# Bias rows, mask columns, causal patterns and residual adds of a decoder layer: other engines, another order

## The chip, the cores and the metric

The kernel runs on the 8 cores of one Trainium2 chip, the same program on each, every core with 2 of the 16 batch elements. The time is the device time in microseconds of the slowest core. There is no communication between cores.

## The reference

One decoder layer, fp32, on x of shape (16, 128, 256), 16 heads of width 16, layer norm behind each residual add:

```python
x = _layernorm(x + attn(x))          # attn: own layer norm (g, b), Q, K, V with biases, causal, Wo, bo
x = _layernorm(x + xattn(x, ctx, mask))   # rmsnorm, keys/values from ctx, masked keys, sigmoid gate * out
x = _layernorm(x + ffn(x))           # router top 2 of 8 experts (gelu, 64 wide) + a shared expert
```

In attention, scores above the diagonal are set to minus infinity ahead of the softmax; in cross attention the masked keys are, and a row with no valid key gives zero. The feed-forward part computes all experts and weights them with the router's two shares.

## The kernel before

Each engine has its own written-out list of calls, and semaphores tie them together. b is the batch element of the core (0 or 1), n is the attention (0 own, 1 cross). All matrices of one element are one 128-row tile.

SyncE issues all loads in one order (`load`, L190): x[0], Wq, x[1], Wk, Wv, context, the context weights (`wb[:, 2:4]`), the mask rows broadcast to 128 partitions, the mask columns, `wo_a`, the three bias rows broadcast to 128 partitions (`row_bc`), then the rest. ScalarE issues one small load, `vecs`.

TensorE starts with twelve bf16 products of 512 columns on constants (`keep_clock`, L686), then `causal_a(0)` (L738), four products that put minus infinity above the diagonal into the score banks S, then `turn_x`, `query_a`, `key_a` and so on. An attention pass of element b is: `maxima_a`/`maxima_b` (bf16 products into S), on DVE `maxima` (L476), the maximum of each head over S; on TensorE `turn_maxima`, then `scores`, which adds for n = 0 the pattern `later` to banks 2 and 3 alone (L759), the fp32 products and the negated maxima; on ScalarE `weights` (L344), two exponentials of 1,024 columns; `attend` on TensorE (L782 sums of the weights, L788 weighted values); on DVE `attended` (L482 reciprocal, L485 product); `out_a`/`out_b`. In the causal pass banks 0 and 1 hold later keys too, and GpSimd's `drop_later_keys` (L253) zeroes their weights with an affine_select ahead of `attend_a`.

GpSimd adds the bias row to the values (`value_bias`, L247, waits for `row_bc`), adds bo to x (`residual_a`, L228) and bs_u to x2 (`residual_c`, L233); TensorE adds these residuals by a product with the identity (L805, L943). GpSimd also computes every reciprocal standard deviation (`rstd`, L221, a pow). DVE computes both xr and x1 from the output of the first attention (`norm_a`, L434), and the queries of the second for even and odd heads (`queries_b`, L471). DVE's `masks` (L575 to L586) makes validity, counts, key bias and the bf16 mask from the two mask loads.

The order on DVE around the change is: maxima(0,0), queries_a(1), masks, attended(0,0), maxima(0,1), statistics_a(0), norm_a(0), normed_b(0), queries_b(0), attended(0,1), maxima(1,0), and the like for the second attention. S is one set of four banks that all four passes share.

Of the kernel before, what the change touches and what calls it, by code (L numbers as in the profile page):

```python
# [43 lines left out]
def decoder_layer(nc, x, ctx_in, mask_rows_in, mask_cols_in, cols_in, rows_in, wa_in, wo_a_in, wb_in, wdn_in,  # L44
                  wup_in, wsu_in, bsd_in, out):
    es = ExitStack()
    with es:
# [10 lines left out]
        def sems(names):  # L58
# [11 lines left out]
        drop = sb("drop", [P, P], BF16)  # L70
# [16 lines left out]
        row_bc = sb("row_bc", [P, 3, D])  # L87

        mask_u8 = sb("mask_u8", [P, NB, P], U8)
        maskc_u8 = sb("maskc_u8", [P, NB], U8)  # L90
        mask_f = sb("mask_f", [P, NB, P])
        mask_any = sb("mask_any", [P, NB])
        none_valid = sb("none_valid", [P, NB])
# [3 lines left out]
        mask_bf = sb("mask_bf", [P, NB, P], BF16)  # L97
# [18 lines left out]
        y_b, z_b, gate, x1, xr, x2, x2_b, o_out = (each(n, [P, D]) for n in (  # L116
            "y_b", "z_b", "gate", "x1_", "xr", "x2_", "x2_b", "o_out"))
        parts = sb("parts", [P, 4, NB, 12])
        mv_x, mv_a, mv_r, mv_b, mv_c = (each(n, [P, 2]) for n in ("mv_x", "mv_a", "mv_r", "mv_b", "mv_c"))
        rs_x, rs_a, rs_r, rs_b, rs_c = (each(n, [P, 1]) for n in ("rs_x", "rs_a", "rs_r", "rs_b", "rs_c"))  # L120
# [18 lines left out]
        (warm_ok, fill_ok, ident_ok, pattern_ok, head_ok, rows_ok, keys_ok) = (  # L139
            sem(n) for n in "warm_ok fill_ok ident_ok pattern_ok head_ok rows_ok keys_ok".split())  # L140
# [4 lines left out]
        (vex_ok, rsx_ok, xn_ok, xbo_ok, t1_mm, t1_sb, qa_mm, qa_sb, ka_mm, ka_sb, va_mm, vr_sb, va_sb, em_ok, ver_ok,  # L145
         rsr_ok, vea_ok, rsa_ok, rec_ok, xr_ok, x1_ok) = sems(
             "vex_ok rsx_ok xn_ok xbo_ok t1_mm t1_sb qa_mm qa_sb ka_mm ka_sb va_mm vr_sb va_sb em_ok ver_ok "
             "rsr_ok vea_ok rsa_ok rec_ok xr_ok x1_ok")
        (kb_mm, kb_sb, vb_mm, vb_sb, den_ok, t2_mm, t2_sb, qb_mm, qb_sb, gate_mm, gate_ok, veb_ok, rsb_ok, x2_ok,
         x2b_ok) = sems("kb_mm kb_sb vb_mm vb_sb den_ok t2_mm t2_sb qb_mm qb_sb gate_mm gate_ok veb_ok rsb_ok x2_ok x2b_ok")  # L150
# [37 lines left out]
        def _(sp):  # L188
# [26 lines left out]
        def _(pool):  # L215
# [6 lines left out]

            def residual_a(b):
# [6 lines left out]
            def residual_c(b):  # L230

                pool.wait_ge(x2_ok[b], 1)
                gp.tensor_tensor(x2_b[b][:, :], x2[b][:, :], row_bc[:, 1, :], ALU.add).then_inc(x2b_ok[b], 1)  # L233
# [8 lines left out]
            def value_bias(b):  # L242
# [4 lines left out]
                gp.tensor_tensor(v_a[b][:, :, 0::2, :], v_a[b][:, :, 0::2, :], pairs(row_bc[:, 2, :]), ALU.add).then_inc(va_sb[b], 1)  # L247

            def drop_later_keys(b):

                pool.wait_ge(e_ok[b], job(0, 0))
                weights = e[b][:, 0:2, :, :, :].rearrange("p r c a q -> p (r c a) q")
# [167 lines left out]
        def _(dve):  # L420
# [183 lines left out]
            for b in range(NB):  # L604
                v.memset(nm[b][:, :, :], 0.0)
                last = v.memset(hs[b][:, :], 0.0)
# [473 lines left out]
```

## Time and profile before

| | |
|---|---|
| median of 3 runs | 72.02 us (71.68 to 72.24) |
| profiled execution | 72.19 us |
| span of its slowest core (core 3) | 69.9 us |
| spans of all cores | 68.2 to 69.9 us |
| busy on core 3: TensorE, DVE, ScalarE, GpSimd | 56.6, 43.0, 21.8, 14.8 us |
| granted clock | 0.986 to 1.000 |

A profile shows for each engine when an instruction ran and what ended the idle time ahead of it. The chain that ended last is followed back from the last instruction: at each step to what released it. Matmul ends are modelled, so the distance of two starts tells more than a busy time. Idle time of an engine off that chain costs nothing.

### The profile page before, as it was taken

The numbers are of one execution on the slowest core, as the hardware profiler recorded it, in microseconds if no ns is written. First come the engines' busy times: TensorE is split into PE (matmuls) and PEld (weight loads), VectorE is DVE, ScalarE is ACT, GpSimd is POOL, SyncE is SP. The second block draws the span as 40 slices with busy tenths as digits, with TensorE's granted clock in tenths as the row PEclk, the third lists the DMA queues.
The fourth block names the chain that finished last, engine by engine and source line by source line (L and its number), as shares of the span: only waits on it lengthen the run. The fifth ranks groups of instructions, "written<-read, shape, count | busy, mean of one in ns | idle before, by whom it ended". The sixth has DMA issues, their size and how long they took to land.

```text
span 69.9 us, 1612 instructions; the slowest of 8 cores (68.2 to 69.9 us)
## 1 busy us (share of the span) xinstructions
PE 56.6 (81%) x646; PEld 42.2 (60%) x646; DVE 43.0 (61%) x110; ACT 21.8 (31%) x46; POOL 14.8 (21%) x38
## 2 busy tenths in 40 slices
PE   3996999999279998696985994963999999999600
PEld 1342989786058756574853764642798779988300
DVE  4635449706609985379968499955488773534530
ACT  2802242357310223800037400059703620190000
POOL 5932000000794007600034000034000060003030
PEclk9999999999999999999999999999999999999996
DMA  0958950049994000000000000000000000000102
GB/s 0 244 85 214 328 186 14 1 158 407 410 395 167 23 0 5 0 0 0 0 0 9 0 0 0 0 9 0 0 0 0 0 0 0 0 9 0 68 7 75
DMA packets 2822, 4.92 MB, mean 70 GB/s; under 512 B 768, under 2 KB 1408, under 8 KB 2816
## 3 DMA queue, kind: packets, MB, share of 16 engines
q1 hardware_dynamic: 2672, 4.83, 21.7%
q8 instruction: 5, 0.08, 0.5%
q10 hardware_dynamic: 144, 0.01, 0.2%
q14 instruction: 1, 0.01, 0.0%
HBM read 4.57 MB, written 0.26 MB: 69 GB/s over the span
## 4 chain that ended last, share of the span: by engine, by line
PE 37%; DVE 19%; DMA 17%; SPq 7%; POOL 6%; issue 5%; ACT 4%; POOLq 1%; DVEq 1%
DMA row_bc<-in_rows 17%; SPq L190 7%; DVE nm L476 6%; PE GA L782 6%; PE GA L895 5%; DVE rec L482 5%; PE GB L663 3%; ACT e L344 3%; PE GA L950 3%; PE GB L788 2%; PE GA L669 2%; POOL rs_r L221 2%; PE GA L663 2%; PE S L764 2%; DVE x L434 2%
## 5 line engine op out<-in xcount | busy, mean ns | idle before, releaser
L476 DVE TENSOR_REDUCE nm<-S 128x16 bf16<-128x2048 f32 x4 | 9.1, 2286 | 1.0 <-PE S L723 0.9
L482 DVE RECIPROCAL rec<-GA 128x256 f32<-128x256 f32 x4 | 7.0, 1757 | 3.8 <-PE GA L782 3.8
L339 ACT ACTIVATE nmt<-GB 128x128 bf16<-128x128 bf16 x4 | 1.1, 280 | 15.0 <-PE GB L751 15.0
L686 PE MATMUL S<-warm_bf 128*128 128x512 bf16 x12 | 4.1, 516 | 1.1 <-DVE warm_bf L593 1.1
L344 ACT ACTIVATE e<-S,key_bias 128x1024 f32<-128x1024 f32 x4 | 4.2, 1111 | 1.5 <-PE S L773 1.5
L221 POOL TENSOR_TENSOR rs_b<-mv_b,neg_half 128x1 f32<-128x1 f32 x2 | 1.1, 548 | 16.6 <-DVE mv_b L431 16.6
L344 ACT ACTIVATE e<-S 128x1024 f32<-128x1024 f32 x4 | 3.9, 1022 | 1.8 <-PE S L773 1.8
L895 PE MATMUL GA<-t,wdn 128*128 128x128 f32 x32 | 4.1, 277 | 0.0
L895 PEld LDWEIGHTS GA<-t,wdn 128*128 128x128 f32 x32 | 4.0, 192 | 0.1
L247 POOL TENSOR_TENSOR v_a<-v_a,row_bc 128x256 f32<-128x256 f32 x2 | 1.4, 724 | 10.7 <-DMA row_bc<-in_rows 10.7
L782 PE MATMUL GA<-e,den_a 128*32 128x256 f32 x32 | 2.1, 385 | 1.8 <-POOL e L253 1.8
L221 POOL TENSOR_TENSOR rs_r<-mv_r,neg_half 128x1 f32<-128x1 f32 x2 | 1.1, 547 | 11.2 <-DVE mv_r L492 11.2
L686 PEld LDWEIGHTS S<-warm_bf 128*128 128x128 bf16 x12 | 1.4, 126 | 3.3 <-issue 1.9
L471 DVE TENSOR_SCALAR q_b<-GB,parity 128x256 f32<-128x256 f32 x4 | 1.8, 479 | 2.6 <-PE GB L663 2.6
L663 PE MATMUL GB<-t,wb 128*128 128x128 f32 x16 | 2.3, 286 | 1.2 <-DVE t L464 1.2
L377 ACT ACTIVATE h<-GA,vecs 128x128 f32<-128x128 f32 x8 | 2.3, 368 | 2.8 <-PE GA L895 2.8
L669 PE MATMUL GB<-wb,o_t 128*128 128x256 f32 x8 | 2.2, 401 | 1.1 <-DVE o_t L485 1.1
L663 PEld LDWEIGHTS GB<-t,wb 128*128 128x128 f32 x16 | 1.9, 191 | 1.7 <-issue 0.9
L221 POOL TENSOR_TENSOR rs_c<-mv_c,neg_half 128x1 f32<-128x1 f32 x2 | 1.1, 548 | 8.5 <-DVE mv_c L431 8.5
L663 PE MATMUL GB<-t,wa 128*128 128x128 f32 x16 | 2.2, 281 | 0.6 <-ACT t L310 0.6
L782 PE MATMUL GA<-e,den_b 128*32 128x256 f32 x32 | 2.1, 385 | 0.6 <-ACT e L344 0.6
L782 PEld LDWEIGHTS GA<-e,den_a 128*32 128x32 f32 x32 | 0.8, 109 | 2.8 <-POOL e L253 2.3
(164 smaller groups left out, 131.0 us busy)
## 6 DMA issues: line engine op xcount, KB each, us to landing
wb<-in_wb SPq DMA_DIRECT2D x2, 512.0 KB, 10.7
wa<-in_wa SPq DMA_DIRECT2D x3, 256.0 KB, 5.5
wdn<-in_wdn SPq DMA_DIRECT2D x1, 584.0 KB, 10.1
wup<-in_wup SPq DMA_DIRECT2D x1, 512.0 KB, 9.1
row_bc<-in_rows SPq DMA_DIRECT2D x1, 384.0 KB, 11.8
x_in<-in_x SPq DMA_DIRECT2D x2, 128.0 KB, 3.1
c_t<-in_ctx SPq DMA_DIRECT2D x1, 256.0 KB, 5.9
wo_a<-in_wo_a SPq DMA_DIRECT2D x1, 256.0 KB, 11.5
```

The source lines that it names most:

```text
L190: sp.dma_start(dst, src).then_inc(loaded, 16)
L221: gp.tensor_tensor(rs[b][:, :], mv[b][:, 1:2], neg_half[:, 0:1], ALU.pow).then_inc(rs_ok[b], 1)
L344: ac.activation(e[b][:, 2 * j:2 * j + 2, :, :, :].rearrange("p r c a q -> p (r c a q)"), S[:, 2 * j:2 * j + 2, :, :, :].rearrange("p r c a ...
L377: last = ac.activation(h[b][:, j, :], GA[b][:, j * P:(j + 1) * P], ACT.Gelu, bias=bd_col[:, j:j + 1])
L476: v.tensor_reduce(nm[b][:, :, 0:HP], S[:, :, :, :, :].rearrange("p r c a k -> p r (c a) k"), op=ALU.max, axis=AX.X, negate=True).then_inc( ...
L482: v.reciprocal(rec[b][:, :], GA[b][:, 0:HALF]).then_inc(rec_ok[b], 1)
L663: last = mm(dst, w[:, k, m * P:(m + 1) * P], src[:, k, :], start=(k == 0), stop=(k == KC - 1))
L669: last = mm(dst, src[:, k, :], w[:, k, :], start=(k == 0), stop=(k == KC - 1))
L686: mm(bank(r).rearrange("p (n k) -> p n k", k=P), warm_bf[:, :], warm_bf[:, :].unsqueeze(1).to_broadcast([P, 4, P]), start=True, stop=True)
L782: last = mm(chunks(GA[b][32 * r:32 * r + 32, 0:HALF]), den[:, a:a + 2, :].rearrange("p a d -> p (a d)"), e[b][:, r, :, a, :], start=(a == ...
L895: last = mm(GA[b][:, j * P:(j + 1) * P], wdn[:, k, j * P:(j + 1) * P], t3[b][:, k, :], start=(k == 0), stop=(k == KC - 1))
L950: last = mm(up_bank(b), hc[b][:, j, :], wup[:, j, :], start=False, stop=(j == EC - 1))
```

## The change

- Loads: the bias rows (now bo and bv, 2 x 256) come as an array that the host laid out 128 times, right behind the context weights; the broadcast mask loads are gone. The mask comes as four loads of two rows from ScalarE's queue, into partitions 0, 32, 64 and 96, and its columns are made by two small products (`mask_columns`). `masks` works on 128x128. keys_ok splits into mask_ok and keys_ok.
- Opening: ten constant products instead of twelve; `causal_a(0)` behind `key_a(0)`; `patterns` makes, with 32 small products and two ScalarE copies, the patterns `later_4` and `causal_4` in the form that 32x32 tiles need; `key_a(0)` is ahead of `turn_x(1)`.
- `scores` of the first attention adds `later_4` to all four banks (`in_tiles`, 16 products 32x32 with 512 columns); `causal_a(1)` uses `causal_4`. `drop_later_keys` is gone.
- Residuals: ScalarE writes x + bo and x2 into the PSUM bank; the products with the identity are gone. bs_u is one more row of `wsu`, against a row of ones in `hs`.
- x1 is computed by GpSimd from xr (x1 = xr times a ratio of deviations); queries_b are ScalarE's.
- Both elements' cross keys and values go through GA[0]. The orders of all engines are written anew. Seven constant products stand in the second attention (`behind_sums`).

```diff
-            load(mask_u8[:, :, :].rearrange("p b k -> p (b k)"), mask_rows_in.to_broadcast([P, NB * P]), mask_ld)
-            load(maskc_u8[:, :], mask_cols_in, mask_ld)
+            load(row_bc[:, :, :].rearrange("p a n -> p (a n)"), rows_in, rows_ld)
             load(wo_a[:, :, :], wo_a_in, woa_ld)
-            load(row_bc[:, :, :].rearrange("p a n -> p (a n)"), rows_in.to_broadcast([P, 3 * D]), rows_ld)
...
+            def norm_a(b):
+                pool.wait_ge(rsa_ok[b], 2)
+                pool.wait_ge(xr_ok[b], 1)
+                gp.tensor_scalar(x1[b][:, :], xr[b][:, :], sd_r[b][:, 0:1], rs_a[b][:, 0:1], ALU.mult, ALU.mult).then_inc(x1_ok[b], 1)
...
-            def drop_later_keys(b):
...
+            act.wait_ge(fill_ok, 2)
+            for r in range(NR):
+                act.dma_start(mask_u8[32 * r:32 * r + NB, :], mask_in).then_inc(mask_ld, 16)
+            act.wait_ge(fill_ok, 3)
...
+            def residual_a(b):
+                act.wait_ge(xbo_ok[b], 1)
+                act.wait_ge(rec_ok[b], 1)
+                ac.activation(GA[b][:, 0:D], x_bo[b][:, :], ACT.Copy).then_inc(res_ok[b], 1)
+            def residual_c(b):
+                act.wait_ge(x2_ok[b], 1)
+                act.wait_ge((h_ok[0], e_ok[1])[b], (1, job(1, NJ - 1))[b])
+                ac.activation(up_bank(b), x2[b][:, :], ACT.Copy).then_inc(res_ok[b], 1)
+            def queries_b(b):
+                act.wait_ge(qb_mm[b], 1)
+                for a in range(2):
+                    last = ac.activation(q_b[b][:, :, a, :], chunks(GB[b][:, 0:HALF]), ACT.Copy, scale=parity[:, a:a + 1])
+                last.then_inc(qb_sb[b], 1)
...
+            def in_tiles(pattern):
+                for i in range(NR):
+                    for r in range(NR):
+                        g = slice(32 * r, 32 * r + 32)
+                        mm(S[32 * i:32 * i + 32, r, :, :, :].rearrange("p c a k -> p (c a) k"), identb[g, g],
+                           pattern[g, i, :].unsqueeze(1).to_broadcast([32, 4, P]), start=True, stop=False,
+                           skip_group_check=True)
...
+            def behind_sums(n):
+                pe.wait_ge(rec_ok[0], 2)
+                keep_busy(n)
```

The new order on TensorE, up to the start of the feed-forward part:

```diff
             keep_clock(3, 10)
-            keep_clock(3, 2)
-            causal_a(0)
             pe.wait_ge(ident_ok, 2)
             turn_x(0)
+            patterns()
             query_a(0)
+            key_a(0)
+            causal_a(0)
             turn_x(1)
-            key_a(0)
-            query_a(1)
             maxima_a(0)
             value_a(0)
-            key_a(1)
+            query_a(1)
             key_b(0)
             turn_maxima(0, 0)
             scores(0, 0)
+            key_a(1)
             value_b(0)
+            mask_columns()
+            causal_a(1)
+            maxima_a(1)
+            attend_a(0)
             value_a(1)
...
             turn_maxima(0, 1)
             scores(0, 1)
+            out_a(0)
+            attend_a(1)
             turn_xr(0)
+            masked_b(0)
             query_b(0)
+            gate_b(0)
             maxima_b(0)
+            key_b(1)
             out_a(1)
+            value_b(1)
             turn_maxima(1, 0)
             scores(1, 0)
```

On DVE the changed part is: maxima(0,0), masks, queries_a(1), mask_columns, maxima(0,1), attended(0,0), statistics_a(0), norm_a(0), normed_b(0), attended(0,1), maxima(1,0). On ScalarE: values_b(0), turned_maxima(0,1), values_a(1), residual_a(0), weights(0,1), queries_b(0), gate_b(0), residual_a(1), keys_b(1), values_b(1), turned_maxima(1,0), weights(1,0). In the end both `down` parts of element 0 stand together, and `statistics_c(1)` is ahead of `norm_c(0)`.

## Rows read from the trace of the kernel before

**Rows 1.** Spans and granted clock of the cores, two of eight

```profile
core 0: 69.5 us, clock 0.992
...
core 3: 69.9 us, clock 0.992
```

**Rows 2.** Core 3, chain that ended last: start us, length us, what

```profile
5.98 11.82 DMA row_bc<-in_rows
...
18.60 1.06 POOL e L253
...
19.70 1.07 PE GA L782 x16
...
20.77 0.87 PE GB L788 x32
...
22.77 0.39 ACT k_b L335
...
30.97 1.76 DVE rec L482
```

**Rows 3.** Core 3, timeline of the opening: start us, us, engine, line, operation

```profile
1.12 4.14 PE L686 MATMUL S<-warm_bf 128*128 128x512 bf16 x12 [1.12 <-DVE warm_bf L593]
...
4.44 0.41 DVE L434 TENSOR_SCALAR xn<-x_in,mv_x,rs_x 128x256 f32<-128x256 f32 x1 [0.74 <-POOL rs_x L221]
...
5.09 1.03 PE L738 MATMUL S<-causal,identb 128*128 128x512 bf16 x4
...
5.96 0.27 PE L675 MATMUL GA<-identf,xn 128*128 128x128 f32 x1
...
7.95 0.27 PE L675 MATMUL GA<-identf,xn 128*128 128x128 f32 x1
...
8.17 1.06 PE L663 MATMUL GA<-t,wa 128*128 128x128 f32 x8
...
8.37 0.41 DVE L448 TENSOR_SCALAR t<-GB,vecs 128x128 f32<-128x128 f32 x1 [0.77 <-PE GB L675]
...
9.06 1.06 PE L663 MATMUL GB<-t,wa 128*128 128x128 f32 x8
```

**Rows 4.** Core 0, timeline of TensorE in the same opening

```profile
6.22 1.42 PE L738 MATMUL S<-causal,identb 128*128 128x512 bf16 x4
```

**Rows 5.** Core 3, key weights: the load issued at 2.16 us, landing time last

```profile
wa<-in_wa SPq DMA_DIRECT2D x1, 256.0 KB, 5.5
```

**Rows 6.** Core 3, timeline of the first attention, 10 to 30 us

```profile
10.51 2.29 DVE L476 TENSOR_REDUCE nm<-S 128x16 bf16<-128x2048 f32 x1 [0.95 <-PE S L723]
...
13.62 0.62 ACT L317 ACTIVATE k_a<-GA,vecs 128x128 f32<-128x128 f32 x2
...
15.13 1.94 ACT L344 ACTIVATE e<-S 128x1024 f32<-128x1024 f32 x2 [0.72 <-PE S L773]
...
23.13 2.29 DVE L476 TENSOR_REDUCE nm<-S 128x16 bf16<-128x2048 f32 x1
...
27.64 0.44 PE L675 MATMUL GB<-identf,xr 128*128 128x128 f32 x2 [0.20 <-DVE xr L434]
...
29.94 0.88 DVE L471 TENSOR_SCALAR q_b<-GB,parity 128x256 f32<-128x256 f32 x2 [1.31 <-PE GB L663]
```

**Rows 7.** Core 3, timeline of the second attention, 31 to 49 us

```profile
31.71 0.40 PE L854 MATMUL S<-mask_bf,drop 32*128 32x512 bf16 x4
...
33.16 2.28 DVE L476 TENSOR_REDUCE nm<-S 128x16 bf16<-128x2048 f32 x1
...
42.69 2.28 DVE L476 TENSOR_REDUCE nm<-S 128x16 bf16<-128x2048 f32 x1
...
45.03 0.23 PE L751 MATMUL GB<-identb,nm 128*128 128x128 bf16 x1
...
46.60 2.12 ACT L344 ACTIVATE e<-S,key_bias 128x1024 f32<-128x1024 f32 x2 [0.75 <-PE S L773]
```

**Rows 8.** Core 3, timeline of the end: residual products of the last stage

```profile
56.11 0.67 PE L943 MATMUL GA<-x_b,identf 128*128 128x256 f32 x2
```

More of the change, by code:

```diff
@@ L69, in decoder_layer @@
         later = sb("later", [P, P], BF16)
-        drop = sb("drop", [P, P], BF16)
+        causal_4, later_4 = (sb(n, [P, NR, P], BF16) for n in ("causal_4", "later_4"))
         head_of = sb("head_of", [P, HP])
@@ L465, in normed_b @@
                                 ALU.mult).then_inc(t2_sb[b], 1)
-            def queries_b(b):
-                dve.wait_ge(qb_mm[b], 1)
-                for a in range(2):
-                    last = v.tensor_scalar(q_b[b][:, :, a, :], chunks(GB[b][:, 0:HALF]), parity[:, a:a + 1], None, ALU.mult)
-                last.then_inc(qb_sb[b], 1)
             def maxima(n, b):
@@ L729, in every_head, with four_rows, patterns @@
                 return S[:, r, :, :, :].rearrange("p c a k -> p (c a) k")
+            def four_rows(dst, pattern):
+                for i in range(NR):
+                    for r in range(NR):
+                        last = mm(dst[32 * r:32 * r + 32, i * P:(i + 1) * P], identb[:, 32 * i:32 * i + 32], pattern[:, :],
+                                  start=True, stop=True)
+                return last
+            def patterns():
+                pe.wait_ge(ident_ok, 2)
+                pe.wait_ge(pattern_ok, 2)
+                four_rows(GA[1], later)
+                four_rows(GB[1], causal).then_inc(four_mm, 1)
+            def in_tiles(pattern):
+                for i in range(NR):
+                    for r in range(NR):
+                        g = slice(32 * r, 32 * r + 32)
+                        mm(S[32 * i:32 * i + 32, r, :, :, :].rearrange("p c a k -> p (c a) k"), identb[g, g],
+                           pattern[g, i, :].unsqueeze(1).to_broadcast([32, 4, P]), start=True, stop=False,
+                           skip_group_check=True)
             def causal_a(b):
                 if b == 0:
+                    pe.wait_ge(ident_ok, 2)
                     pe.wait_ge(pattern_ok, 2)
[L735 to L739 removed]
+                    for r in range(NR):
+                        mm(every_head(r), identb[:, :], causal[:, :].unsqueeze(1).to_broadcast([P, 4, P]), start=True,
+                           stop=False, skip_group_check=True)
+                else:
+                    pe.wait_ge(four_sb, 2)
+                    pe.wait_ge(e_ok[0], job(0, 1))
+                    in_tiles(causal_4)
             def maxima_a(b):
@@ L756, in scores @@
                 pe.wait_ge(nm_ok[b], n + 1)
-                masked = (2, 3) if n == 0 else ()
-                for r in masked:
-                    mm(every_head(r), identb[:, :], later[:, :].unsqueeze(1).to_broadcast([P, 4, P]), start=True,
-                       stop=False, skip_group_check=True)
+                if n == 0:
+                    if b == 0:
+                        pe.wait_ge(four_sb, 1)
+                    in_tiles(later_4)
                 for c in range(KC):
@@ L763, in scores @@
                         g = slice(32 * r, 32 * r + 32)
-                        mm(S[:, r, c, :, :], k[b][g, c, :], q[b][g, c, :, :], start=(c == 0 and r not in masked), stop=False,
+                        mm(S[:, r, c, :, :], k[b][g, c, :], q[b][g, c, :, :], start=(n == 1 and c == 0), stop=False,
                            skip_group_check=True)
@@ L1054 @@
         ("ctx", A(ctx_2048).reshape(CORES, NB, P, KC, P).transpose(0, 4, 1, 3, 2)),
[L1055 to L1056 removed]
+        ("mask", mask.reshape(CORES, NB, P)),
     ]
```

272 lines of the change are left out of this document (138 added, 134 removed).

## Prediction

> **What bounds the kernel now.** I read the spans of the cores first. They lie within 1.7 us, cores 0 and 3 at the end [rows 1], and all at nearly full granted clock, so no die is disturbed. Then the chain that ended last on core 3: it waits for the bias rows, issued at 5.98 us and on the way for 11.82 us; after them come the bias on the values and GpSimd's 1.06 us of zeroing later keys, and only then, at 19.70, the first attend [rows 2]. From there the chain walks through four attention passes: DVE maxima (2.29), TensorE products, ScalarE exponentials, TensorE attend (1.07 + 0.87), DVE reciprocal (1.76) [rows 2, 6]. Two batch elements share each engine, and the order in which their pieces stand on DVE and TensorE sets the period. Last I read the timeline of the opening on two cores. The clock is the second bound there: on core 3 the four causal products start 3.97 us after the first warm-up one [rows 3], on core 0 5.10 us after it [rows 4], twelve at 0.43 us each, which for 512 columns is the 1.2 GHz level; four at the high level take 0.87 (5.09 to 5.96). xn is ready at 4.85 (4.44 + 0.41), yet the first transpose starts at 5.96: it stands behind warm-up and causal products [rows 3].
>
> **The change, stage by stage (core 3).**
>
> Opening. Ten warm-up products instead of twelve and causal_a(0) behind the keys let turn_x(0) start at about 4.9 instead of 5.96. The new patterns (32 bf16 products into 32 partitions each) lie beside the evacuation of t1, for which TensorE waits anyway. ScalarE issues four small mask loads ahead of its table load; if the table load stands behind them, ScalarE is ready near 5.2, when t1 needs it. Bounds: nothing, or up to 1.2 later if each issue is twice as dear, of which the next limit hides most. That limit is the key weights: issued at 2.16, on the way 5.5 [rows 5], so key_a(0) starts at 7.66, not 8.17, however early the queries are. Then key_a 0.89 (9.06 - 8.17), causal 0.87, turn_x(1) with its DVE write 0.83 (7.95 to 8.78) [rows 3]: 7.66 + 0.89 + 0.87 + 0.83 = 10.25, maxima(0,0) starts at 10.3 against 10.51 [rows 6]. Two constant copies on ScalarE (128x512 each) end before key_a does.
>
> First attention. After turn_x(1) starts at 9.42 TensorE has the transposes, the maxima products and three projections of 0.89, so turn_maxima(0,0) comes at 12.75 (DVE is done at 12.6). From it to the exponentials takes 1.57 (45.03 to 46.60) where no pattern is added [rows 7]. The pattern now comes as 16 tiles of 32x32 with 512 columns. Below: 0.22, one full-width pass (0.87 / 4); above: 0.87, four passes, if only tiles of different rows overlap. Four row tiles were 0.40 busy together [rows 7], and sixteen column-tiled products 1.07 [rows 2], so each kind overlaps by itself; no row shows tiles that differ in both. I take 0.35; the upper bound adds 0.5 in each of two passes on the path and 0.3 in causal_a(1), 1.3 in all. The Trainium skill ("TensorE: Matmul & The Clock Gate", Measured speedup vs the span model) says that sixteen 32x32 tiles run together 10.6 times as fast as one after the other; by that page the pattern would be 16 x 0.22 / 10.6, an estimate of 0.33 us, and the sum would stand while its upper bound fell away. So exp(0,0) runs 14.65 to 16.6 (1.94), keys_a(1) 0.62 [rows 6] behind it to 17.2, half a microsecond for products and hand-over, and maxima(0,1) runs 17.7 to 20.0. Before it ran 23.13 to 25.42: 5.4 earlier. Three things make this: the value bias no longer waits for the rows (256 KB in plain rows right behind the context weights; I put them at 12 us, needed at 17.7); the affine_select of 1.06 is gone, since masking is inside the products; and maxima(0,1) stands ahead of the reciprocal instead of behind it.
>
> Given back. attend_a(0) starts when values_b(0) is off ScalarE, about 17.65, and ends at 19.6 (1.94); value_a(1) is in front of turn_maxima(0,1), so that starts at 20.5 with the maxima ready at 20.0. exp(0,1): 20.5 + 1.57 + 0.35 = 22.4 to 24.35. The residual write of ScalarE (0.39, like k_b [rows 2]) stands ahead of it, behind rec(0) at 21.8, just hidden: were rec later, each microsecond would show in full. Queued behind attend_a(1) on TensorE, which waits for the exponentials until 24.4, are turn_xr(0) and query_b(0): xr is ready about 25.5, TensorE free at 26.35. From the transpose to q_b took 2.30 (27.64 to 29.94) [rows 6]: 28.65. q_b on ScalarE is two writes of 0.39 in place of 0.88 on DVE; with products and hand-over maxima(1,0) starts at 29.9. DVE, blocked behind normed_b(0) to 27.2, has done reciprocal and product (1.76 + 0.5) by 29.5. Before it started at 33.16 [rows 7]: 3.3 remains of 5.4.
>
> Second attention. The period from maxima(1,0) to maxima(1,1) is 9.53 (33.16 to 42.69) [rows 7]. It is maxima, exponentials, attend, reciprocal; what DVE loses (0.88 for q_b, about half a microsecond for x1, a small aggregate) is not in it: DVE waits there. The cover of x1 on GpSimd is the same wait; its pow and 0.7 us are due only at add_b. value_b(1) in front of turn_maxima(1,0) costs 0.3. So 9.8: maxima(1,1) at 39.7 against 42.69, 3.0 ahead. The seven keep-busy products (0.22 each) stand where TensorE waits for the maxima; without that cover they would cost 1.5.
>
> End. The chain is TensorE, nearly without a gap, from attend_b(1) on. The two identity products with x2 go: 0.67 busy [rows 8], 0.45 in the queue, so 0.9 for both elements; ScalarE's two copies lie beside other work. down(0) in one piece lets inner(0) start earlier, which closes perhaps 0.4 of small waits. norm_c(0) behind statistics_c(1) puts both output stores side by side: 0.2 lost. Net 1.1.
>
> Sum for core 3: 3.0 + 1.1 = 4.1, span 69.9 to 65.8. The slowest of eight counts, and another core's key weights or clock can come later: I add 0.5, about the distance of cores 0 and 3 [rows 1]: 66.3. The profiled execution was 72.19, 2.29 over its longest span, and 0.17 above the median of 72.02: 66.3 + 2.29 - 0.17 = 68.4.
>
> **Rivals.**
>
> Cold start. On cores like core 0 the high clock comes only among the causal products [rows 4]. With ten products its warm-up ends at 5.4 (1.12 + 4.25), still at 1.2 GHz, and then come transposes, narrow tiles and fp32 projections with small gaps. If the high level comes only after key_a(0), patterns, queries and keys cost twice: turn_x(0) 5.4, patterns 5.85 to 6.75, queries to 8.55, keys to 10.35, causal to 11.25 against 9.42. That core is 1.8 late, 1.3 beyond my allowance: 69.7. For it: core 0 had the low level for all twelve. Against: TensorE stays nearly gapless.
>
> Given back in full. The path through ScalarE (residual, exponentials, q_b, copies in strict order) or tiles at the upper bound (+1.3), with waits in the end as before (+1.1): 70.4 to 71.2. For it: ScalarE has nine more pieces, each able to hold exponentials. Against: ScalarE was 31% busy.
>
> Hidden anyway. Core 0 did not end on the rows' wait and is at 69.5 [rows 1], so taking the wait away alone gives 0.4; if the reordering returns all, 71.6.
>
> Slower. The clock falls to 1.2 GHz inside the kernel, in the new waits of TensorE (23.4 to 24.4, 33.7 to 34). Each microsecond of TensorE work on the chain then costs one more; to lose 4.1 + 0.7 it must stay low over some five microseconds of such work, about ten of the clock. Price at seven: 75. Against: TensorE idled through the affine_select ahead of 19.70 before [rows 2], at least 1.06 us, with no fall.
>
> **Numbers.** Forecast 0.50, cold start 0.22, given back 0.14, hidden anyway 0.08, slower 0.06. The range takes tiles at 0.22 and no allowance for another core, with a shorter end, at the bottom (66.8), and the middle of "given back" at the top (70.6). One per cent, 0.7 us, is about what a measurement of this kernel can tell: faster 0.86, same 0.07, slower 0.07.
>
> **What would show it.** key_a(0) starts where the key weights land, 7.7; maxima(0,0) at 10.3; no DMA in the chain after it; later_4 tiles under 0.4 us; maxima(0,1) at 17.7 with the reciprocal behind; maxima(1,0) at 29.9 and maxima(1,1) at 39.7; TensorE ends about 1.3 earlier relative to maxima(1,1). It is wrong if some core starts key_a(0) beyond 8.5 with products at double length, if exponentials wait for ScalarE's copies, or if the granted clock shows the low level past 20 us.

## The result, and the profile after

| | before | after |
|---|---|---|
| median, timed side by side | 72.13 us (71.68 to 73.7, 4 runs) | 69.97 us (69.5 to 70.23, 4 runs) |
| ratio | | 0.9753 [0.9709, 0.9797] |
| profiled execution | 72.19 us | 70.0 us |
| span of the slowest core | 69.9 us (core 3) | 68.2 us (core 0) |
| spans of all cores | 68.2 to 69.9 us | 66.6 to 68.2 us |

In some executions, of the kernel before above all, cores show a lower granted clock and the time is 1.5% or more longer; medians and ranges here take in all executions, ratios and their intervals only the undisturbed ones.

The kernel is 2.5% faster, where I forecast 5%: 69.97 us against 68.4. The direction and the path of core 3 through the attentions came as forecast; the gain is half the size. The spans and granted clocks of the cores, two of eight, answer to [rows 1]:

```profile
core 0: 68.2 us, clock 1.000
...
core 3: 66.7 us, clock 1.000
```

The core that I had followed, core 3, went from 69.9 to 66.7 us; the slowest is now core 0, 1.5 us behind it. So the trace has to be read on both.

Core 3 was also a special core before. Core 0 before, DVE's first maxima (start us, us, engine, line, operation, then the idle time before it and what ended it):

```profile
12.03 2.29 DVE L476 TENSOR_REDUCE nm<-S 128x16 bf16<-128x2048 f32 x1 [0.95 <-PE S L723]
...
22.75 2.29 DVE L476 TENSOR_REDUCE nm<-S 128x16 bf16<-128x2048 f32 x1
```

From maxima(0,0) to maxima(0,1) it is 10.72 us there, and 10.72 or 10.73 on five cores more, 11.13 on core 4 and 12.62 (23.13 - 10.51 [rows 6]) on core 3. The wait for the bias rows cost 1.9 us, but in full on core 3 alone. Core 0 was nearly as slow for another reason, its opening: maxima(0,0) at 12.03.

Core 3 after, timeline of DVE and of the pattern tiles (columns as above), answering to [rows 6] and [rows 7]:

```profile
7.56 1.16 PE L692 MATMUL GA<-t,wa 128*128 128x128 f32 x8
...
10.20 2.29 DVE L503 TENSOR_REDUCE nm<-S 128x16 bf16<-128x2048 f32 x1
...
12.97 0.43 PE L807 MATMUL S<-later,identb 32*32 32x512 bf16 x16
...
17.80 2.29 DVE L503 TENSOR_REDUCE nm<-S 128x16 bf16<-128x2048 f32 x1 [0.68 <-PE S L779]
...
20.01 1.75 DVE L509 RECIPROCAL rec<-GA 128x256 f32<-128x256 f32 x1
...
29.98 2.29 DVE L503 TENSOR_REDUCE nm<-S 128x16 bf16<-128x2048 f32 x1 [0.47 <-PE S L779]
...
39.71 2.28 DVE L503 TENSOR_REDUCE nm<-S 128x16 bf16<-128x2048 f32 x1
```

The four maxima (L503) start at 10.20, 17.80, 29.98 and 39.71 us; the forecast was 10.3, 17.7, 29.9 and 39.7. The reciprocal (L509) stands behind maxima(0,1), and the only DMA in core 3's chain is the key weights ahead of key_a(0). The sixteen pattern tiles (L807) start at 12.97 and the fp32 products behind them (L849) at 13.34: 0.37 us for what I put at 0.35. Tiles that differ in rows and in columns do overlap: four full-width products of this kind took 0.87 [rows 3]. From maxima(1,1) to the end, though, it is 66.7 - 39.71 = 27.0 us, where 26.1 was forecast and 27.2 was the time before (69.9 - 42.69 [rows 7]). All eight cores show both figures within 0.1 us.

By stretches, on a core that neither waited for the rows before nor has the gap described below: maxima(0,0) to (0,1) fell from 10.72 to 7.61 us, (0,1) to (1,0) grew from 10.03 to 12.18, (1,0) to (1,1) grew from 9.53 to 9.73. So the new order brings 0.8 us between the first and the last maxima on such a core, core 3's wait for the rows 1.9 more, and maxima(0,0) starts at 9.87 to 10.57 us on the eight cores instead of 10.51 to 12.03.

Core 0, timeline of the first attention:

```profile
7.94 1.16 PE L692 MATMUL GA<-t,wa 128*128 128x128 f32 x8 [0.54 <-DMA wa<-in_wa]
...
18.15 1.07 PE L867 MATMUL GA<-e,den_a 128*32 128x256 f32 x16
...
20.19 1.08 PE L873 MATMUL GB<-e,v_a 128*32 128x128 f32 x32 [0.96 <-issue]
20.39 1.75 DVE L509 RECIPROCAL rec<-GA 128x256 f32<-128x256 f32 x1
...
28.78 1.75 DVE L509 RECIPROCAL rec<-GA 128x256 f32<-128x256 f32 x1
...
31.53 2.29 DVE L503 TENSOR_REDUCE nm<-S 128x16 bf16<-128x2048 f32 x1 [0.47 <-PE S L779]
...
41.26 2.28 DVE L503 TENSOR_REDUCE nm<-S 128x16 bf16<-128x2048 f32 x1
```

Two things set it back. key_a(0) starts 0.38 us later than on core 3, at the end of its wait for the key weights. And inside `attend_a(0)`, between the sums of the weights (L867) and the weighted values (L873), TensorE stands for 0.96 us with nothing to wait for that the profile shows. From reciprocal to reciprocal it is 28.78 - 20.39 = 8.39 us on core 0 and 7.22 on core 3, where the second reciprocal starts at 27.23. The chain that ended last has the same gap (start us, length us, what):

```profile
2.09 5.80 DMA wa<-in_wa
...
7.94 1.16 PE GA L692 x8
...
19.22 0.96 issue
20.19 1.08 PE GB L873 x32
```

The list of DMA queues in two windows of one microsecond, 17 to 18 on core 0 and then 15 to 16 on core 3, tells the two cores apart (queue, kind: packets, MB, share of 16 engines' time):

```profile
q8 instruction: 1, 0.02, 6.1%
```

```profile
q8 instruction: 1, 0.02, 6.1%
```

One packet of a queue of kind "instruction" passes between 15 and 16 us on core 3 and between 17 and 18 on core 0. Cores 0 and 2, with gaps of 0.96 and 1.24 us, and core 7 with 0.42 have it in the window that starts at 17, core 4 with 0.33 at 16, core 6 at 16 without a gap, and cores 1, 3 and 5 without a gap at 15. In the kernel before it passed in the windows from 17 to 19, and no core had a gap, though the first attend began at 18.00 to 19.70; the list of instructions is another one there, so the two kernels can't be compared by the window alone. The theory: TensorE's sequencer has run out of its fetched instructions, because the fetch queued behind the weight loads (`wdn`, `wup`, `wsu`), which now leave earlier than before (`wdn` at 6.43 to 6.72 us on the eight cores instead of 7.70 to 12.61).

In the tail, TensorE of core 0 from attend_b(1) to its last product (columns: window us, length, busy us of PE, PEld, DVE, ACT, POOL with counts, granted clock, DMA share, GB/s):

```profile
47.30:64.20 16.90, 16.41 (x156) 12.83 (x156) 9.39 (x35) 6.32 (x19) 1.09 (x2) 1.00 0.01 2
```

It is busy 16.41 of 16.90 us. On core 3 before, from 48.70 to 65.90, it was 16.95 of 17.20. So the busy time fell by 0.54 us, where I had counted on 0.9, and the waits grew from 0.25 to 0.49. One of them is the spread of the router's weights, which waits for ScalarE (timeline of core 0):

```profile
53.68 1.09 PE L1002 MATMUL GB<-identf,comb 128*64 128x128 f32 x16 [0.31 <-ACT hs L399]
```

### The profile page after: what moved, and what is told of

It reads as the page before. It is cut to its first block, busy times and chain, and to the rows that moved or that the text cites. A ratio compares the mean times of both kernels' runs of the same rounds, so it can differ in the third digit from the quotient of the medians.

```text
span 68.2 us, 1772 instructions; the slowest of 8 cores (66.6 to 68.2 us)
## 1 busy us (share of the span) xinstructions
PE 57.1 (84%) x717; PEld 40.6 (59%) x717; DVE 39.5 (58%) x102; ACT 25.8 (38%) x56; POOL 13.1 (19%) x40
## 4 chain that ended last, share of the span: by engine, by line
PE 57%; ACT 11%; DVE 9%; DMA 9%; issue 6%; SPq 2%; POOLq 1%; POOL 1%; DVEq 1%; ACTq 0%
ACT e L352 9%; DMA wa<-in_wa 9%; PE GA L867 6%; PE S L849 6%; PE GA L692 6%; PE GA L698 6%; PE GA L981 6%; PE GB L873 4%; DVE nm L503 3%; PE GB L692 3%; DVE rec L509 3%; PE GA L1029 2%; SPq L190 2%; PE S L807 2%; PE S L779 2%
## 5 line engine op out<-in xcount | busy, mean ns | idle before, releaser
L503 DVE TENSOR_REDUCE nm<-S 128x16 bf16<-128x2048 f32 x4 | 9.2, 2290 | 1.2 <-PE S L779 1.2
L509 DVE RECIPROCAL rec<-GA 128x256 f32<-128x256 f32 x4 | 7.0, 1753 | 3.7 <-PE GA L867 3.7
L372 ACT ACTIVATE q_b<-GB,parity 128x256 f32<-128x256 f32 x4 | 1.7, 470 | 4.1 <-PE GB L692 4.1
L867 PE MATMUL GA<-e,den_a 128*32 128x256 f32 x32 | 2.1, 384 | 1.0 <-ACT e L352 1.0
L692 PE MATMUL GB<-t,wb 128*128 128x128 f32 x16 | 2.3, 286 | 0.8 <-DVE t L498 0.8
L873 PE MATMUL GB<-e,v_a 128*32 128x128 f32 x64 | 2.1, 274 | 1.0 <-issue 1.0
L692 PE MATMUL GA<-t,wa 128*128 128x128 f32 x16 | 2.3, 288 | 0.5 <-DMA wa<-in_wa 0.5
L867 PE MATMUL GA<-e,den_b 128*32 128x256 f32 x32 | 2.1, 385 | 0.7 <-ACT e L352 0.6
L460 DVE BATCH_NORM_STATS2 parts<-GA 128x6 f32<-128x256 f32 x3 | 1.3, 426 | 2.5 <-PE GA L892 2.5
L692 PEld LDWEIGHTS GB<-t,wb 128*128 128x128 f32 x16 | 1.9, 191 | 1.3 <-DVE t L498 0.8
```

Of the source, the lines that this page charges most:

```text
L503: v.tensor_reduce(nm[b][:, :, 0:HP], S[:, :, :, :, :].rearrange("p r c a k -> p r (c a) k"), op=ALU.max, axis=AX.X, negate=True).then_inc( ...
L509: v.reciprocal(rec[b][:, :], GA[b][:, 0:HALF]).then_inc(rec_ok[b], 1)
L692: last = mm(dst, w[:, k, m * P:(m + 1) * P], src[:, k, :], start=(k == 0), stop=(k == KC - 1))
L867: last = mm(chunks(GA[b][32 * r:32 * r + 32, 0:HALF]), den[:, a:a + 2, :].rearrange("p a d -> p (a d)"), e[b][:, r, :, a, :], start=(a == ...
L873: last = mm(GB[b][32 * r:32 * r + 32, c * P:(c + 1) * P], v_[b][:, NR * c + r, a:a + 2, :].rearrange("p a d -> p (a d)"), e[b][:, r, c, a, :],
```

## Experiments

Each line of the diffs is against the changed kernel unless it says otherwise. Times of one call are side by side with the kernel before, and the ratio is to it. The kernel before is the less steady of the two: the changed kernel, timed again in another call, took 69.94 us instead of 69.97, but its ratio was 0.9614 instead of 0.9753. So I compare runs of different calls in microseconds, and read nothing into differences of 0.3 us or less between calls.

**Weight loads of the feed-forward part held back.**

```diff
             load(wb[:, 4], wb_in[:, 4], wob_ld)
+            sp.wait_ge(nm_ok[1], 1)
             load(wdn[:, :, :], wdn_in, wdn_ld)
```

> The changed kernel, with one wait more: SyncE issues wdn, bsd, wup and wsu (1.2 MB, first used at 49 us) only after the maxima of element 1 (20 us) instead of at 6.6 us. In the changed kernel TensorE stood still for 0.96 us on core 0, 1.24 on core 2, 0.42 on core 7, 0.33 on core 4 between the sums and the values of attend_a(0) (L867 to L873), with no wait in the program there; the other four cores did not. On the four the packet of the instruction queue q8 ran in the 17th us (or 16th), on the others in the 15th or 16th. Theory fetch: TensorE's next block of instructions came late because it stood behind the weight loads. Then the stall is gone on all cores, all eight run 7.2 us from the first to the second reciprocal, and the slowest core goes from 68.2 to about 67.2, the time from 70.0 to about 69.0. Rival: the stall belongs to these narrow products or to the engine, whatever the loads do; then some cores still show 0.3 to 1.2 us there and the time stays at 70.0.

69.19 us (68.98 to 69.64), ratio 0.9651 [0.9567, 0.9736]. Core 0, DMA queues at 14 to 15 us, and then the timeline of core 1, now the slowest (line numbers are one higher than in the changed kernel):

```profile
q8 instruction: 1, 0.02, 5.8%
```

```profile
8.56 1.16 PE L693 MATMUL GA<-t,wa 128*128 128x128 f32 x8 [0.87 <-DMA wa<-in_wa]
...
21.00 1.75 DVE L510 RECIPROCAL rec<-GA 128x256 f32<-128x256 f32 x1
...
28.22 1.75 DVE L510 RECIPROCAL rec<-GA 128x256 f32<-128x256 f32 x1
```

The packet passes in the window from 14 us (from 13 on core 2), no core has the gap, and from reciprocal to reciprocal it is 7.21 to 7.22 us on all eight. This holds beyond this run. In the six profiles with these loads held back no core of 48 has the gap; in the six with the loads in their early place 25 of 48 have it, and in each profile at least two. So it is shown that the early loads cause the gap. That they do it through the fetch is read from the packet: on the 25 cores with a gap it passes in the windows from 16 to 19 us, and with the loads held back in those from 13 to 15 on 46 of 48 cores. No run moved the fetch alone. What is left between the cores is the key weights: core 1 starts key_a(0) at 8.56, a microsecond after core 3 of the changed kernel.

**A shorter chain in the end.** `shared_down(0)` goes between the halves of `down(0)`, and ScalarE takes `shared_inner(0)` first.

```diff
             down(0, (0, 1))
+            shared_down(0)
             down(0, (2, 3))
             out_b(1)
-            shared_down(0)
...
+            shared_inner(0)
             share_of_two(0)
             inner(0)
-            shared_inner(0)
```

> The changed kernel, with shared_down(0) back between the two halves of down(0) and shared_inner(0) back ahead of share_of_two(0) and inner(0) on ScalarE, as before the change. Theory wait: spread(0) writes the bank GB[0] that shared_inner(0) reads, so in the new order it waits for the end of shared_inner(0), 53.63 on core 0, instead of running behind turn_comb(0) at 53.2. With the old order spread(0) starts about 0.5 us earlier relative to maxima(1,1), and the end 0.4 to 0.6 us earlier: 69.5. Rival: the end is bound by TensorE's own work and inner(0), which now starts 0.4 later; then the end keeps its distance of 26.9 us from maxima(1,1) and the time is 70.0 to 70.3.

70.18 us (70.06 to 71.64), 0.977 [0.9728, 0.9812]: nothing gained. Three cores had the gap of `attend_a(0)` here too, so the end has to be read by itself. Core 0:

```profile
40.59 2.28 DVE L503 TENSOR_REDUCE nm<-S 128x16 bf16<-128x2048 f32 x1
...
52.72 1.09 PE L1002 MATMUL GB<-identf,comb 128*64 128x128 f32 x16
...
54.98 1.10 PE L1029 MATMUL GA<-wup,hc 128*128 128x256 f32 x4 [0.38 <-DVE hc L585]
```

The spread (L1002) starts 12.13 us behind maxima(1,1) instead of 12.42 (53.68 - 41.26), its wait is gone, but `up(0,0)` (L1029) starts 14.39 behind instead of 14.20 (55.46 - 41.26), since it now waits for DVE (0.38). From maxima(1,1) to the end it is 27.1 to 27.4 us on the eight cores, against 26.9 to 27.0 in the changed kernel. The wait taken from one engine came back at the next.

**Reciprocal ahead of the second maxima.**

```diff
-            maxima(0, 1)
             attended(0, 0)
+            maxima(0, 1)
```

> The changed kernel, with attended(0,0) ahead of maxima(0,1) on DVE again, as before the change. The forecast put most of its gain on this exchange and said that 2 of it are given back by the next stage. By that: maxima(0,1) starts at about 21.1 instead of 17.8 (waits for the sums at 18.9, reciprocal 1.76, product 0.42), turn_maxima(0,1) 3 us later, and maxima(1,0) between 2.0 and 3.0 later than 30.0; time 72.0 to 73.0. Rival, hidden anyway: the exchange only shifts a wait, since attend_a(1), turn_xr(0) and query_b(0) stand in a row on TensorE behind it; then maxima(1,0) is under 1 us later and the time is 70 to 71.

73.38 us (72.86 to 73.78), 1.0205 [1.0075, 1.0336]: slower than the kernel before. On core 5, at full clock, maxima(0,0) to maxima(1,0) takes 34.06 - 11.46 = 22.6 us against 19.78: 2.8 us for this one exchange, within an order of all other calls that was written for the new place. The kernel before needed 20.76 with its own order. Core 1 lost more, as its timeline and the busy time by stretches (columns as above) show:

```profile
23.58 0.29 PE L836 MATMUL GB<-identb,nm 128*128 128x128 bf16 x1 [2.30 <-DVE nm L503]
...
24.38 2.09 PE L849 MATMUL S<-q_a,k_a 32*128 32x256 f32 x16
```

```profile
22.00:23.00 1.00, 0.00 (x0) 0.00 (x0) 1.00 (x1) 0.00 (x0) 0.00 (x0) 1.00 0.00 0
25.00:26.00 1.00, 1.00 (x16) 0.84 (x12) 0.00 (x0) 0.00 (x0) 0.45 (x2) 0.50 0.00 0
```

TensorE idled 2.30 us for the maxima, and then the granted clock fell to 0.50, the 1.2 GHz level: the same sixteen products (L849) took 2.09 us instead of 1.15. Four of the eight cores fell so, behind idle times of 2.03, 2.09, 2.30 and 2.65 us; three kept the high level behind 1.69 to 1.75. But core 5 idled as long as the longest and kept it too:

```profile
24.69 0.23 PE L836 MATMUL GB<-identb,nm 128*128 128x128 bf16 x1 [2.65 <-DVE nm L503]
```

So the length of this one wait does not decide it alone, and no run here says what else does.

**The bias rows as a broadcast again,** in their new place.

```diff
-            load(row_bc[:, :, :].rearrange("p a n -> p (a n)"), rows_in, rows_ld)
+            load(row_bc[:, :, :].rearrange("p a n -> p (a n)"), rows_in[0:1].to_broadcast([P, 2 * D]), rows_ld)
```

> The changed kernel, its two bias rows again broadcast from one row in memory (2 KB read by all 128 partitions) in the same place of the queue. Theory hidden: in the kernel before, the queue stood idle from 10.5 to 14 us behind the broadcasts and GpSimd waited 10.7 us; here the rows land between 13 and 16 instead of 12, still ahead of attend_a(0) at 18, and the time stays at 70.0 (within 0.3). Rival: the wait for the rows comes back in front of attend_a(0), GpSimd shows some microseconds of it, the other loads are pushed into the time when TensorE's instructions are fetched, and the time is 70.7 or more.

71.1 us (70.6 to 72.01), 0.9872 [0.9775, 0.9968]: a microsecond worse. The rows were late but in time; core 1:

```profile
14.47 0.73 POOL L257 TENSOR_TENSOR v_a<-v_a,row_bc 128x256 f32<-128x256 f32 x1 [6.77 <-DMA row_bc<-in_rows]
```

The values are needed near 18 us. Two other things stand out in the profile: gaps of 0.90 to 1.24 us in `attend_a(0)` on four cores, and on core 0 a cold opening:

```profile
6.09 0.45 PE L704 MATMUL GA<-identf,xn 128*128 128x128 f32 x1 [0.61 <-DVE xn L468]
...
7.66 2.08 PE L692 MATMUL GB<-t,wa 128*128 128x128 f32 x8
```

The transposes (L704) waited 0.61 us for xn there and the queries (L692) took 2.08 us instead of the 1.16 of every other core: the "cold start" rival. It belongs to the profiled execution, which took 72.01 us; the others, at 70.6 to 71.13, are slower than the changed kernel too. The gaps are the only cause that I can name for them, and it isn't shown: the changed kernel has such gaps as well, on four cores, at 69.97.

**The rows laid out, alone, in the kernel before.**

```diff
             load(wb[:, 2:4], wb_in[:, 2:4], wkv_ld)
+            load(row_bc[:, :, :].rearrange("p a n -> p (a n)"), rows_in, rows_ld)
...
-            load(row_bc[:, :, :].rearrange("p a n -> p (a n)"), rows_in.to_broadcast([P, 3 * D]), rows_ld)
```

> The kernel before, with one part of the change alone: the three bias rows (3 x 256) laid out 128 times by the host and loaded right behind the context weights, and a wait of out_a(0) on its own weights, which the old order covered. The mask loads stay broadcast. Forecast (hidden anyway for most cores): the wait of 10.7 us of GpSimd for the rows goes, core 3's attend_a(0) starts at about 18.5 instead of 19.7, the cores that did not wait keep their time, and the slowest of eight gains 0.4: 71.7. Rival: the broadcast load held back the whole queue (the DMA engines stood idle from 10.5 to 14 us), so masks and other weights come earlier too and all cores gain, 0.8 or more; time 71.2 or less.

71.92 us with a longest span of 69.6, in one execution that can be compared; the three others took 74.0 to 74.27, so there is no interval. Core 3:

```profile
12.09 2.29 DVE L476 TENSOR_REDUCE nm<-S 128x16 bf16<-128x2048 f32 x1 [0.95 <-PE S L723]
...
13.66 0.73 POOL L247 TENSOR_TENSOR v_a<-v_a,row_bc 128x256 f32<-128x256 f32 x1 [6.53 <-ACT v_a L323]
...
22.81 2.29 DVE L476 TENSOR_REDUCE nm<-S 128x16 bf16<-128x2048 f32 x1
```

The value bias waits for ScalarE's values, no longer for the rows (17.80 before [rows 2]). From maxima(0,0) to maxima(0,1) core 3 now takes 22.81 - 12.09 = 10.72 us like the other cores, 1.9 less than before. Yet the span is only 0.3 shorter, since the opening of this execution came 1.6 us later on that core (12.09 against 10.51). So the load does its work, and what hides it is another core's, or another execution's, late opening: the rows alone can't bring the slowest core under what its opening gives.

**The residuals on TensorE again** (on top of the held loads).

```diff
-                pe.wait_ge(res_ok[b], 1)
+                pe.wait_ge(xbo_ok[b], 1)
+                pe.wait_ge(rec_ok[b], 1)
+                mm(GA[b][:, 0:D], identf[:, :], x_bo[b][:, :], start=True, stop=False)
                 pe.wait_ge(o_ok[b], 1)
```

The same stands in the end with x2, and ScalarE's four copies are left out.

> The changed kernel with the four late loads held back as in e1_late_loads (69.2), and the residuals again added by TensorE, as products with the identity, instead of written by ScalarE. The forecast gave the two products of the last stage 0.9 us on the path and those of the first attention nothing: 70.1. Rival: the end of the changed kernel has found other waits (it ran 26.9 us from maxima(1,1), 27.2 before), so ScalarE's writes bring only 0.3: 69.5. In the span from maxima(1,1) to the end: 27.8 by the forecast, 27.2 by the rival.

70.17 us (69.96 to 70.27), 0.9762 [0.9719, 0.9805]; 0.98 us over the run with the held loads (70.17 - 69.19, in two calls). Core 0, DVE:

```profile
30.13 2.29 DVE L500 TENSOR_REDUCE nm<-S 128x16 bf16<-128x2048 f32 x1 [0.48 <-PE S L776]
...
38.10 1.76 DVE L506 RECIPROCAL rec<-GA 128x256 f32<-128x256 f32 x1 [2.52 <-PE GA L864]
...
40.29 2.28 DVE L500 TENSOR_REDUCE nm<-S 128x16 bf16<-128x2048 f32 x1
```

The end takes 67.8 - 40.29 = 27.5 us on this core and 27.3 to 27.5 on all eight, against 26.9 to 27.2 with held loads alone. By the medians of the cores that is 0.4 us, not the 0.9 of my sum. As much again stands in the second attention, maxima(1,0) to rec(0), 38.10 - 30.13 = 7.97 against 7.54 with held loads alone, where I had priced `out_a(1)` at nothing. It is 0.4 on every core.

**Full-width patterns** (on top of the held loads): the 16 tiles become four products of 128x512 each time, and `patterns` is left out.

```diff
-                    in_tiles(later_4)
+                    for r in range(NR):
+                        mm(every_head(r), identb[:, :], later[:, :].unsqueeze(1).to_broadcast([P, 4, P]), start=True,
+                           stop=False, skip_group_check=True)
```

> The changed kernel with the late loads held back (69.2), and both patterns added by four full-width products each instead of sixteen 32x32 ones; the products and copies that make the tiled patterns are gone. In the changed kernel sixteen tiles took 0.36 us (13.35 to 13.71), four full-width products take 0.87. Theory: the tiles are worth 0.5 in each scores of the first attention and 0.35 in causal_a(1), all on the path: 70.3 to 70.6, and maxima(1,0) starts 1.0 to 1.4 later after maxima(0,0). Rival: part lies beside ScalarE's work (nmt, keys_a(1)), and 56 instructions fewer help: 69.6 or less.

71.72 us (71.33 to 72.2), 0.9986 [0.9946, 1.0026]: all of the gain is gone. Core 0, and then the opening of core 2:

```profile
10.38 2.29 DVE L503 TENSOR_REDUCE nm<-S 128x16 bf16<-128x2048 f32 x1
...
31.43 2.29 DVE L503 TENSOR_REDUCE nm<-S 128x16 bf16<-128x2048 f32 x1 [0.48 <-PE S L777]
```

```profile
6.00 0.45 PE L704 MATMUL GA<-identf,xn 128*128 128x128 f32 x1 [0.51 <-DVE xn L468]
...
7.28 2.07 PE L692 MATMUL GB<-t,wa 128*128 128x128 f32 x8 [0.61 <-ACT t L319]
```

maxima(0,0) to maxima(1,0) is 31.43 - 10.38 = 21.05 against 19.8: 1.25 us for the width, on every core. Without the tiles this stretch would be longer than the 20.76 of the kernel before; the new order pays only with them. The rest is an opening at the low clock on cores 2 and 4 (queries 2.07 us instead of 1.16). Ahead of the queries TensorE waits 0.61 us for ScalarE's t on every core, a wait that the small products of `patterns` otherwise fill. In the eleven profiles with them, one core of 88 began its queries so (core 0 of the broadcast run); without them two of eight did.

**No keep-busy products** (on top of the held loads).

```diff
-            behind_sums(3)
...
-            behind_sums(4)
```

> The changed kernel with the late loads held back (69.2), without the seven constant products of the second attention. Theory: they stand where TensorE waits for the maxima, so they cost nothing; without them TensorE idles 1.4 and 1.2 us in a row there, and the clock stays high as it did before the change: 69.2 within 0.3. Rival: they hold the clock. In the run with the sums first TensorE idled 2.3 us and ran at 0.50 of its clock from 24.9 to 28.1 afterwards; then here some cores show 0.5 after 44 us and the time is 70 or more.

72.42 us (72.05 to 74.44, five executions, no ratio): 3.2 us worse than with them (69.19, in another call). Core 7, stretches and timeline:

```profile
41.00:42.00 1.00, 0.06 (x1) 0.00 (x0) 1.00 (x2) 0.00 (x0) 0.00 (x0) 1.00 0.00 0
47.00:48.00 1.00, 1.00 (x28) 1.00 (x24) 1.00 (x1) 0.27 (x2) 0.00 (x0) 0.50 0.00 0
```

```profile
42.06 0.23 PE L837 MATMUL GB<-identb,nm 128*128 128x128 bf16 x1 [1.00 <-DVE nm L504]
...
46.70 1.92 PE L874 MATMUL GB<-e,v_b 128*32 128x128 f32 x32
```

TensorE is 6% busy at 41 to 42 us, waits again behind it, and from 47 on the granted clock is 0.50; the weighted values (L874) take 1.92 us instead of 1.06. Cores 1, 5, 6 and 7 show mean clocks of 0.951 to 0.963, with spans of 68.5 to 69.9 us; the four others had the same waits, kept the high level and took 66.7 to 67.1.

One profile could be an accident, but the granted clock is on record for every core of every execution. In this run 21 of 40 core spans have a mean under 0.98. Eleven runs have the products: in nine of them, the changed kernel among them, none of 288 has; in the full-width run 4 of 80, and in the run with the reciprocal first 25 of 40. The kernel before has no such products: timed beside these runs it shows 24 of 232, in 15 of 29 executions, all of them of 72.67 us and more. Where its clock fell there, no profile shows.

**Twelve warm-up products** (on top of the held loads): `keep_clock(3, 12)` in place of 10.

> The changed kernel with the late loads held back (69.2), with twelve constant products at the start instead of ten. Theory: key_a(0) starts where its weights land (7.4 to 8.6 us), so a warm-up longer by 0.43 to 0.86 us is hidden on cores with the high clock early and keeps cores with a late clock from doing queries and keys at double length; nm(0,0) between 10.0 and 11.2 as with ten, and no core beyond 11.5: 69.2 within 0.3. Rival: the two products push turn_x(0) and with it the queries behind the key weights' landing on the late cores: 69.5 to 70.

69.65 us (69.36 to 70.26), 0.9593 [0.9522, 0.9663]. No core starts maxima(0,0) beyond 11.0, but nothing is gained, and on core 0 the context weights came late instead.

```profile
13.18 1.16 PE L693 MATMUL GA<-c_t,wb 128*128 128x128 f32 x8 [0.80 <-DMA wb<-in_wb]
```

**Key weights ahead of x[1]** (on top of the held loads).

```diff
+            load(wa[:, 1], wa_in[:, 1], wk_ld)
             load(x_in[1][:, :], x[1], x_ld[1])
-            load(wa[:, 1], wa_in[:, 1], wk_ld)
```

> The changed kernel with the late loads held back (69.2), and Wk loaded ahead of x[1] instead of behind it. Theory: the landing of the key weights bounds key_a(0) (7.4 to 8.6 us); 128 KB less ahead of them bring it about 0.4 us forward, x[1] lands later but is needed only at 8.2: key_a(0) at 7.0 to 8.1, everything behind it 0.4 earlier, 68.8. Rival: DVE stands at statistics_x(1), which is ahead of queries_a(0), until x[1] lands (about 6.9 instead of 6.0), so the maxima get no earlier, or later: 69.2 or more.

69.2 us (69.0 to 69.26), 0.9514 [0.9475, 0.9554]; the changed kernel beside it 0.9614. key_a(0) starts at 6.98 to 7.75 us on all cores and the spans are 66.4 to 67.2. x[1] is the late one now, on core 5:

```profile
7.99 0.43 DVE L461 BATCH_NORM_STATS2 parts<-x_in 128x6 f32<-128x256 f32 x1 [1.51 <-DMA x_in<-in_x]
```

The median equals that of the held loads alone (69.19, in another call), so this move gains nothing that shows; the rival had said 69.2 or more. Against the changed kernel of the same call (69.94) it is 0.7 us better, so the held loads pay in this call too.

**The old mask loads, unused,** behind the rows, to see what had kept the queue in order before.

```diff
             load(row_bc[:, :, :].rearrange("p a n -> p (a n)"), rows_in, rows_ld)
+            load(mrow_u8[:, :], mrows_in.to_broadcast([P, NB * P]), old_ld)
+            load(mcol_u8[:, :], mcols_in, old_ld)
```

> The changed kernel, with the two old mask loads added again behind the bias rows (256 bytes broadcast to 128 partitions, and 128 rows of 2 bytes); nobody uses them, only SyncE waits for them ahead of the stores. Their old effect on the queue: in the kernel before the DMA engines were idle from 10.5 to 14 us behind them. Theory: it was the mask loads that stopped the queue, so the weights behind them come 3 to 4 us later, TensorE's instruction packet falls on the 17th us or later on more cores, and the slowest core is 0.3 to 1 us later: 70.3 to 71.0. Also open: the time was 2.3 us above the longest span before and is 1.8 now; if these loads make that, it is 2.3 here. Rival: the queue passes them in under 1 us and the time is 70.0.

70.21 us (69.52 to 71.09), 0.9626 [0.954, 0.9712]. The queue did not stop: `wdn` leaves at 7.8 to 8.2 us, about 1.5 later than in the changed kernel. Seven of eight cores have the gap, of 0.42 to 1.70 us; core 5:

```profile
20.70 1.08 PE L879 MATMUL GB<-e,v_a 128*32 128x128 f32 x32 [1.70 <-issue]
```

**The changed kernel again,** beside the last two.

> The changed kernel once more, beside the others on the same chip: 70.0, ratio 0.975, the stall between L867 and L873 on two to four of the eight cores.

69.94 us (69.78 to 70.3), 0.9614 [0.9565, 0.9663]; gaps on cores 5 (0.42) and 6 (0.90) this time. Cores 1 and 3 have the packet at 17 us without a gap, but their key weights came later too, key_a(0) started at 8.90 and 8.94, and `attend_a(0)` only at 19.1 instead of 17.7 to 18.4. A late packet costs nothing where the products are later still. Which cores have the gap changes from run to run.

## Why the prediction was right and wrong

**Opening, first attention, given back, second attention: right on core 3.** The four maxima came within 0.1 us, key_a(0) at 7.56 for 7.66, the tiles at 0.37 for 0.35. The estimate of 0.33 us that I worked out from the Trainium skill ("TensorE: Matmul & The Clock Gate", Measured speedup vs the span model) is close to the 0.37 of the trace. The steps between the maxima hold as well: the exponentials of (0,1) started at 22.54 for 22.4, xr was ready at 25.51 for 25.5, q_b started at 28.62 for 28.65. One part is luck: core 3's key weights landed as before, while in the repeated run its key_a(0) started at 8.94. The width of the patterns alone was worth 1.25 us by the full-width run, and the place of maxima(0,1) 2.8 in the new order. What I had wrong in the reading is whose gain it was: of the 5.4 us by which maxima(0,1) came forward, 1.9 was the wait for the rows, which only core 3 had in full.

**End: the step that failed first.** "Net 1.1" was 0.2: 27.0 us behind maxima(1,1) against 27.2. The term "0.9 for both elements" for the identity products of x2 was mis-sized: the run with them measured 0.4, and TensorE's busy time in the tail fell by 0.54. The "perhaps 0.4 of small waits" could not close at all, since TensorE waited only 0.25 us in the tail before; it waits 0.49 now, 0.24 more. The spread waits 0.31 us for ScalarE, and DVE is next in line behind that, as the shared-first run shows. The 0.2 lost at the stores did not come: from TensorE's last product to the end it is 4.0 us before and after. So 0.4 - 0.24 gives the 0.2 measured. I had taken TensorE as the only limit of a stage in which ScalarE and DVE are close behind. Missed: 0.9 us.

**Allowance of 0.5 for the slowest core.** On core 0 the late key weights took 0.38 us, and the stretch with the gap 1.17 more than without, together 1.55: 1.0 over the allowance. The first I had named, the second is no step of mine; held loads took it away, for 0.8 us (69.97 to 69.19, in two calls). I had asked what the rows gain by leaving early, and not what every later load does. On core 3 before, `wdn` left SyncE's queue at 12.61 us; with the rows laid out alone it left at 7.97, and in the changed kernel at 6.63. That core was again the exception: on the seven others it left at 7.70 to 9.28 before. So the two broadcasts together held the queue for long on one core of eight, and either alone, in the mask-load run and the run with broadcast rows, on none.

**Outside the span.** I carried 2.29 - 0.17 = 2.12 us over; it was 70.0 - 68.2 = 1.8. That took 0.3 back, by luck: no step of the forecast has it. Added up: 65.8 + 0.5 + 2.12 = 68.4 was forecast; + 0.9 + 1.0 - 0.3 gives 70.0, the measured time.

**Keep-busy products: priced by half.** I put them under a wait, where they cost nothing, and that held: the period is 9.73 us with and without them. But their worth had no term: without them 3.2 us go. It was in the sum silently, through the durations at the high level. So the "slower" rival's mechanism is real, and the change carries its remedy. My argument against it, that TensorE idled at least 1.06 us before 19.70 with no fall (1.82 by the trace), says little about the waits of 2 us and more in the reciprocal-first run, where four of five cores fell.

**The rivals.** "Hidden anyway" holds for the load alone (0.3), as far as one execution tells, but not for the reordering. "Given back in full" failed on the tiles and the attentions, and was nearly right on the end, where 0.2 of 1.1 came. It names 70.4 to 71.2, whose middle is 70.8, not the 70.6 of my range. "Cold start" did not happen in the changed kernel's profile, but did in two variants, on three cores, behind TensorE waits of 0.5 to 0.6 us between 5.5 and 7.3 us; waits as long on other cores had no such effect.

## What to carry to other kernels

Follow the slowest core and one more, before the change and not only after it: a saving read on one core is worth what the next core leaves of it. When a load leaves earlier, list all that stands behind it in its queue, and ask what they now collide with, instruction fetch included; holding back loads that are due late is cheap. And in a stage where TensorE is busy 97% (16.41 of 16.90), work taken from it need not be worth its time: here 0.9 us of it brought 0.4, for the others are close behind.

## What was not expected of the hardware

**Instruction fetch.** Packets on a queue of kind "instruction" pass among the loads, six with 0.10 MB in all on core 0. Where the one that passes at 13 to 15 us on a free queue is late to 16 or beyond, TensorE stands 0.33 to 1.70 us between two groups of one call, on 25 of 48 cores. The Trainium skill ("Runtime: NRT & Kernel Launch", Instruction fetch mechanics) has the sequencer stream blocks of 16 KiB through a DMA queue of its own, at a cost that is mostly hidden; here the trace agrees on the size (0.10 MB in six packets), and the cost shows where the fetch meets weight loads of 0.5 MB.

**The clock.** The granted level of 0.50 inside the kernel came after an idle time of 2.03 to 2.65 us on four cores, and, without the keep-busy products, behind three waits of 0.6 to 1.2 us in a row on four more (1.00, 1.15 and 0.63 on core 7). Cores with the same waits kept the high level in both runs.

**Open.** The time outside the longest span was 2.3 us in the kernel before and 1.8 in the changed kernel. Neither the broadcast rows nor the old mask loads brought it back, nor did the laid-out rows take it from the kernel before (71.92 - 69.6 = 2.3). No run here says what does.
